# A session tile gated and scored in one step of nine, instead of over two steps of ten

## The chip, the cores and the metric

The kernel runs on one core of one Trainium2 chip. The metric is the time of one launch in device microseconds (us); it is given as the median of several runs of the same kernel.

## What is computed

The reference scores sessions of items against all items of a graph. The part that matters here is its second half:

```python
graph_item_embs = acc / (LAYERS + 1)                      # 12501 x 128, from two sparse products
combined = graph_item_embs[items] + item_features[items]
seq_hidden = take_along_axis(combined, alias_inputs)      # 1024 sessions x 50 places x 128
mask = (inputs != 0)
hs = sum(seq_hidden * mask, places) / sum(mask, places)
nh = tanh(concat([pos_b, seq_hidden]) @ w_1)
nh = sigmoid(nh @ glu1_w.T + glu1_b + (hs @ glu2_w.T)[:, None, :])
beta = nh @ w_2 * mask
sess_emb = sum(beta * seq_hidden, places)
scores = W_K * l2norm(sess_emb) @ l2norm(graph_item_embs).T   # 1024 x 12501, the output
```

The output is 51 MB of float32.

## The kernel before

The first 3.6 ms or so sort the 150,000 edges and run the two sparse products (gather rows, one-hot matrices, matmuls). The change does not touch them. Then the table of combined rows is stored to HBM, the rows are normalised and turned, and the **session stage** begins, which the change reorders.

**Tiles, slots and blocks.** The 1024 sessions are eight tiles of 128 (ST = 8). A tile has 50 places, in 13 groups (NG) of four, the last of two. Its scores are 25 blocks (OB) of 512 columns; five blocks (OG) fill a stage buffer, and each full buffer is stored by one DMA of 1280 KB. There are three stage buffers.

**Steps.** All engines walk through the same steps t = 0 to 9 (`session_steps`). In step t the kernel does three things side by side: it *turns* tile t (its 50 gathered places are transposed and go through the hidden layer to `nh`, and are summed into the mean `hs`), it *gates* tile t-1 (gate product, sigmoid, weights `beta`, weighted sum into the session vector), and it *scores* tile t-2 (25 matmuls against the table `total`, evacuation with a scale, stores). So step 8 only gates and scores, and step 9 only scores. A step has 13 slots g, and in each slot one group is turned, one is gated, and two score blocks are made.

**Who does what.** The order on each engine is written out by hand, and each engine executes it in order:
- GpSimd (POOL) issues the gathers, one indirect DMA per place (L574), 50 for a tile. There are two buffers `seq`; the gathers of tile t+1 go into the buffer of tile t-1, ten places at a time, as soon as VectorE's gating of those places has released them (`s_used`, L998).
- TensorE (PE): the transposes of a group (`turn`, L1225), the hidden product (L1233), the gate product (`gate_input`, L1241), the weighing with `w_2` (`weigh`, eight small matmuls for four places, L1253), the scores (L1210), and at the start of a step the transposes of session vector and mean (L1269, L1272).
- VectorE (DVE): adding a group's places to the mean (`gather_side`, L965), the weights (L989) and adding the places to the session (`gate_side`, L965), the gate input, product plus mean term, from PSUM (`gate_input`, L1008), the scores of every other block (L388), the mean at the end of a step (L1033), the session vector (L1041), its square and scale.
- ScalarE (ACT): the copy of the transposes (L1399), tanh (L1389), sigmoid (L1405), the other half of the score blocks (L386), the root (L1433) and the copy of the turned session vector (L1408).
- SyncE (SP) issues the 40 stores (L501). It issues store m once its five blocks are staged, then waits until store m-1 has landed and frees that buffer, and only then looks at store m+1:

```python
for q in range(pieces):
    ...
    sp.dma_start(...).then_inc(s_out[m % STAGES], 16)
    if m:
        landed(m - 1)
```

The gate product of one group has one PSUM bank (`ps_hid[0]`), so the next waits until VectorE has read it; the scores have two banks, the gate buffer and `ps_beta` two each.

Of the kernel before, what the change touches and what calls it, by code (L numbers as in the profile page):

```python
# [92 lines left out]
GL = 10  # L93
PIECES = 7
# [6 lines left out]
assert OB <= 2 * NG and OB == 5 * OG and NBLK % PIECES == 0 and ST % 2 == 0  # L101


def build(nc, x, out):
    ctx = ExitStack()
    with ctx:
# [256 lines left out]
        def score_blocks(g):  # L363

            return range(max(0, 2 * g - 2), min(2 * g, OB))
# [215 lines left out]
        def _(dve):  # L581
# [394 lines left out]
            def step(t, par, gated, c):  # L976
# [23 lines left out]
                def gate_input(g):  # L1000

                    l0, wl = SGS[g]
                    if g == 0:
# [5 lines left out]
                                      ps_hid[0][:, 0:wl * P].rearrange("p (l s) -> p l s", s=P),  # L1009
                                      hs_w.unsqueeze(1).to_broadcast([P, wl, P]), ALU.add).then_inc(s_zin, 1)  # L1010
                for g in range(NG):
                    if gated and g:
                        gate_input(g - 1)
                    if c:
                        for j in score_blocks(g):
                            evacuate_scores(dve, 0, c, j)
                    if first:
                        gather_side(g)
                    if gated and g > 1:
                        gate_side(g - 2)  # L1020
                if gated:
                    gate_input(NG - 1)
                if c:
                    for j in score_blocks(NG):
                        evacuate_scores(dve, 0, c, j)
                if first:
                    join(hs, s_hsl, t * NG)
                    dve.wait_ge(s_join, t + max(0, t - 1) + 1 if isinstance(t, int) else 2 * t)
                    dve.tensor_tensor(hs[:, 0, :], hs[:, 0, :], hs[:, 1, :], ALU.add).then_inc(s_hsum, 1)
                    dve.wait_ge(s_hsum, t + 1)  # L1030

                    wait(dve, s_ht, t)
                    dve.tensor_scalar(hs_n, hs[:, 0, :], cinv[:, bass.ds(t, 1)], None, ALU.mult).then_inc(s_hsn, 1)  # L1033
                if gated:
                    gate_side(NG - 2)
                    gate_side(NG - 1)
# [251 lines left out]
        def _(act):  # L1288
# [92 lines left out]
            def step(t, par, gated, c):  # L1381
# [42 lines left out]
                if gated:  # L1424
                    gates(NG - 1)
# [31 lines left out]
```

## Time and profile before

| | us |
|---|---|
| median of 3 runs | 4302.93 (4292.88 to 4308.22) |
| the profiled execution | 4286.47 |
| its span | 4284.7 |
| first gather of the session stage | 3591.4 |
| session stage, from the end of step 0 to the end of the span | 3667.8 to 4284.7 |

The profiled execution is 1.8 us longer than its span, and lies 16.5 us below the median of the runs. Busy times are the profile's; a matmul's end is modelled, so that adjacent matmuls overlap in the rows: the distance of two starts is what one costs its engine, the row's length is when its result is there. A landmark of each step is the mean's last instruction (L1033), which ends the turning of a tile.

### The profile page before, as it was taken

To read this page: it belongs to the slowest core of one execution; us is meant where nothing else is said; L and a number is where in the kernel's file an instruction comes from. 1 tells how busy PE (TensorE), PEld (TensorE's weight loads), DVE (VectorE), ACT (ScalarE), POOL (GpSimd) and SP (SyncE) were. 2 spreads that over 40 slices of the span, in tenths; PEclk is the share of its full clock that TensorE was granted. 3 is DMA by queue.
4 is the path that set the end of the run, shared out by engine and by line. 5 is a ranking of instruction groups with operands and counts; after the bars stand their busy time and mean duration, and the time that the engine had idled before them with its cause. 6 is when DMAs were issued, how large, how long until landed. Compare 5 with 4: busy or idle time off the path is not lost.

```text
span 4284.7 us, 86928 instructions
## 1 busy us (share of the span) xinstructions
PE 3093.9 (72%) x20226; PEld 2625.3 (61%) x20227; DVE 3335.8 (78%) x10596; ACT 1535.6 (36%) x4545; POOL 2718.9 (63%) x2771
## 2 busy tenths in 40 slices
PE   6969968995996799656456666656556554698888
PEld 4948857884886688655455555555555553354544
DVE  7979989998999899877777777877667666465665
ACT  6948926861883589000000000000000004454543
POOL 0066656656566566677677777777777775776640
PEclk9989989998998899998788888888888887888999
DMA  0011111111111111232432212222122123599993
GB/s 10 0 45 42 41 38 47 41 39 44 40 43 40 41 43 40 64 102 62 117 86 52 53 52 52 53 53 53 52 53 53 52 61 85 52 120 121 133 136 143
DMA packets 150574, 263.10 MB, mean 61 GB/s; under 512 B 48655, under 2 KB 101182, under 8 KB 145182
## 3 DMA queue, kind: packets, MB, share of 16 engines
q0 software_dynamic: 88000, 180.40, 22.9%
q1 hardware_dynamic: 7074, 51.86, 2.9%
q10 hardware_dynamic: 55228, 27.70, 2.3%
q8 instruction: 112, 1.84, 0.2%
q14 instruction: 160, 1.31, 0.1%
HBM read 195.73 MB, written 64.05 MB: 61 GB/s over the span
## 4 chain that ended last, share of the span: by engine, by line
POOL 27%; DVE 25%; issue 19%; PE 16%; DVEq 6%; DMA 6%; POOLq 0%; ACT 0%; ACTq 0%; SPq 0%
POOL arena L558 23%; DVE arena L828 8%; PE ps_app L1164 5%; DVE arena L796 4%; POOL arena L574 4%; DVE arena L751 3%; PE ps_val L1125 3%; DVEq L802 3%; DMA scores<-arena 2%; DMA arena<-combined_rows,idx 2%; DVE arena L758 2%; PE ps_app L1210 2%; PE ps_idx L1122 2%; DVEq L796 1%; DVEq L828 1%
## 5 line engine op out<-in xcount | busy, mean ns | idle before, releaser
L1164 PE MATMUL ps_app<-arena 128*128 x11520 | 1646.7, 304 | 813.9 <-DVE arena L828 408.3
L1164 PEld LDWEIGHTS ps_app<-arena 128*128 128x128 f32 x11520 | 1534.5, 215 | 935.2 <-issue 932.6
L558 POOL DMA_INDIRECT arena<-in_emb,arena x1175 | 1190.0, 1013 | 856.5 <-issue 344.0
L828 DVE TENSOR_TENSOR arena<-arena,ps_app 128x256 f32 x2880 | 1187.4, 412 | 341.2 <-PE ps_app L1164 291.7
L796 DVE TENSOR_SCALAR arena<-iota_r,arena 128x256 f32<-128x256 f32 x2880 | 1196.5, 417 | 234.2 <-issue 213.5
L558 POOL DMA_INDIRECT arena<-h_rows,arena x1175 | 1132.1, 964 | 376.5 <-issue 372.9
L1312 ACT ACTIVATE arena<-arena 125x128 bf16<-125x128 bf16 x3360 | 1065.5, 570 | 200.7 <-DVE arena L749 200.7
L1367 ACT ACTIVATE arena<-arena 128x128 f32 x70 | 20.6, 295 | 1869.1 <-ACTq L1360 1867.7
L1125 PE MATMUL ps_val<-arena 125*128 125x288 bf16 x3600 | 640.9, 287 | 0.0
L1122 PE MATMUL ps_idx<-arena 125*128 125x288 bf16 x2400 | 496.1, 288 | 42.9 <-ACT arena L1312 42.3
L574 POOL DMA_INDIRECT arena<-combined_rows,idx x400 | 387.5, 969 | 182.9 <-issue 116.7
L1125 PEld LDWEIGHTS ps_val<-arena 125*128 125x128 bf16 x3600 | 416.4, 116 | 32.1
L1122 PEld LDWEIGHTS ps_idx<-arena 125*128 125x128 f16 x2400 | 270.7, 116 | 73.4 <-issue 40.5
L751 DVE TENSOR_SCALAR arena<-iota_t,arena 125x288 bf16<-125x288 bf16 x1200 | 277.3, 295 | 0.0
L965 DVE SCALAR_TENSOR_TENSOR arena<-arena 128x128 f32<-128x128 f32 x736 | 210.2, 347 | 61.2 <-PE ps_idx L1225 33.5
L1210 PE MATMUL ps_app<-arena 128*128 128x512 f32 (+1 forms) x400 | 207.1, 642 | 22.8 <-DVE arena L388 21.6
L1299 ACT ACTIVATE arena<-arena,base_h 125x240 f32<-125x240 bf16 x255 | 101.7, 482 | 332.2 <-issue 224.7
L1405 ACT ACTIVATE arena<-arena,gb 128x512 f32<-128x512 f32 (+1 forms) x104 | 73.5, 707 | 192.3 <-DVE arena L1008 192.1
L1253 PEld LDWEIGHTS ps_app<-w,arena 128*128 128x128 f32 x800 | 109.9, 200 | 44.4 <-issue 40.5
L1078 PE MATMUL ps_rank<-arena,ident 125*125 125x240 f32 x170 | 52.2, 472 | 104.6 <-DVE arena L648 104.6
L1210 PEld LDWEIGHTS ps_app<-arena 128*128 128x128 f32 x400 | 72.8, 203 | 87.8 <-issue 47.1
L749 DVE TENSOR_TENSOR arena<-iota_q,arena 125x512 bf16<-125x512 bf16 x300 | 126.0, 420 | 0.0
(224 smaller groups left out, 2003.5 us busy)
## 6 DMA issues: line engine op xcount, KB each, us to landing
scores<-arena SPq DMA_DIRECT2D x32, 1280.0 KB, 18.0
arena<-in_emb,arena POOLq DMA_INDIRECT x1175
arena<-h_rows,arena POOLq DMA_INDIRECT x1175
scores<-arena SPq DMA_DIRECT2D x8, 1130.5 KB, 21.8
arena<-combined_rows,idx POOLq DMA_INDIRECT x400, 14.6
h_rows<-arena ACTq DMA_DIRECT2D x7, 896.0 KB, 4.8
combined_rows<-arena ACTq DMA_DIRECT2D x7, 896.0 KB
arena<-in_emb ACTq DMA_DIRECT2D x6, 896.0 KB
```

Source lines behind the costliest of these rows:

```text
L558: pool.indirect_dma_start(out=gath[:, at:at + D], out_offset=None, in_=table[:, :], in_offset=bass.IndirectOffsetOnAxis(ap=idx_s[:, TG0[k] ...
L574: pool.indirect_dma_start(out=seq[par][:, l, :], out_offset=None, in_=comb[:, :], in_offset=bass.IndirectOffsetOnAxis(ap=idx50[:, par, l:l ...
L751: dve.tensor_scalar(oht[e, n, u, 0:cap], iota_t[e, 0:cap], tf[e, bass.ds(at0 + u, 1)], None, ALU.is_equal)
L796: return dve.tensor_scalar(hot[:, n, u, :], iota_r[:], row_s[:, at], val_s[:, at], ALU.is_equal, ALU.mult)
L802: dve.load(bins[n], tab_w[:, bass.ds(half, W // 2)])
L828: ins = dve.tensor_tensor(part, part, ps_app[n][:, u, :], ALU.add)
L965: ins = dve.scalar_tensor_tensor(out=sums[:, u, :], in0=rows[:, l0 + u, :], scalar=weights(l0 + u), in1=sums[:, u, :], op0=ALU.mult, op1=A ...
L1122: pe.matmul(ps_idx[:, 0:cap], ohi[0:EP, n, m * P:m * P + P, u], o, start=False, stop=False, skip_group_check=True)
L1125: ins = pe.matmul(ps_val[:, 0:cap], ohv[0:EP, n, m * P:m * P + P, u], o, start=False, stop=False, skip_group_check=True)
L1164: ins = pe.matmul(ps_app[b][:, u, r * P:r * P + P], hot[:, b, u, r * P:r * P + P], gath[:, bass.ds(offs[u], D)], start=True, stop=True)
L1210: pe.matmul(ps_score[b][:, 0:w], sess_t[:, par, :], total[:, at:at + w], start=True, stop=True).then_inc(s_sc[b], 1)
L1312: ins = act.activation(ohv[e, n, m * P:m * P + P, u], ohq[e, n, :, u], ACT.Copy, scale=v[e, at])
```

## The change

The steps become nine: in step t tile t is turned, and tile t-1 is gated **and** scored. In slots 0 to 6 two groups are gated per slot, in slot 7 the session vector is finished, and in slots 8 to 12 five score blocks per slot are made. Three orders within a slot change with it. On TensorE the weighing of the last slot's two groups now stands ahead of this slot's transposes, and the two gate products at the slot's end. On VectorE the order is gather_side(g), gate_side(2g-2), gate_side(2g-1), gate_input(2g), gate_input(2g+1). On ScalarE the root and the copy of the session vector move to slot 8, and the sigmoids go behind the tanh. The gate product gets a second PSUM bank, `ps_z[1]`, which is the first score bank. The diff, without the removed loops (they stand in the code above):

```diff
@@ -91,6 +91,10 @@
+GATED = -(-NG // 2)
+SCORED = GATED + 1
+PER = 5
...
@@ -349,6 +353,8 @@
+        ps_z = [ps_hid[0], ps_score[0]]
...
@@ -357,12 +363,16 @@
         def session_steps(eng, step):
-            for t in range(ST + 2):
-                step(t, t % 2, 1 <= t <= ST, (t // 2 - 1, t % 2) if t >= 2 else None)
+            for t in range(ST + 1):
+                step(t, t % 2, t >= 1, ((t - 1) // 2, (t - 1) % 2) if t >= 1 else None)
         def score_blocks(g):
-            return range(max(0, 2 * g - 2), min(2 * g, OB))
+            return range(min(OB, max(0, PER * (g - SCORED))), min(OB, max(0, PER * (g - SCORED + 1))))
+
+        def gate_groups(g):
+
+            return range(max(0, 2 * g), min(2 * g + 2, NG))
         def score_block(c, j):
...
@@ -1006,45 +1016,19 @@
                     dve.tensor_tensor(gate[:, ((1 - par) * NG + g) % 2, 0:wl * P].rearrange("p (l s) -> p l s", s=P),
-                                      ps_hid[0][:, 0:wl * P].rearrange("p (l s) -> p l s", s=P),
+                                      ps_z[g % 2][:, 0:wl * P].rearrange("p (l s) -> p l s", s=P),
                                       hs_w.unsqueeze(1).to_broadcast([P, wl, P]), ALU.add).then_inc(s_zin, 1)
...
+                def finish_session():
...
+                def session_scale():
...
+                    if first:
+                        gather_side(g)
+                    if gated:
+                        for j in gate_groups(g - 1):
+                            gate_side(j)
+                        for j in gate_groups(g):
+                            gate_input(j)
+                        if g == GATED:
+                            finish_session()
+                        if g == SCORED:
+                            session_scale()
+                        for j in score_blocks(g):
+                            evacuate_scores(dve, 0, c, j)
+                if first:
+                    join(hs, s_hsl, t * NG)
+                    dve.wait_ge(s_join, 2 * t + 1)
+                    dve.tensor_tensor(hs[:, 0, :], hs[:, 0, :], hs[:, 1, :], ALU.add).then_inc(s_hsum, 1)
+                    dve.wait_ge(s_hsum, t + 1)
+                    wait(dve, s_ht, t)
+                    dve.tensor_scalar(hs_n, hs[:, 0, :], cinv[:, bass.ds(t, 1)], None, ALU.mult).then_inc(s_hsn, 1)
+                if first and t + 2 <= ST:
+                    fill_session(t + 2, par)
...
@@ -1205,6 +1213,7 @@
                 b, n, at, w = score_block(c, j)
                 if j == 0:
                     pe.wait_ge(s_sstc, 2 * i + par + 1)
+                    pe.wait_ge(s_zin, (2 * i + par + 1) * NG)
                 pe.wait_ge(s_scev[b], n)
                 pe.matmul(ps_score[b][:, 0:w], sess_t[:, par, :], total[:, at:at + w],
...
@@ -1237,8 +1246,12 @@
                     l0, wl = SGS[g]
                     pe.wait_ge(s_tanh, (t - 1) * NG + g + 1)
-                    wait(pe, s_zin, (t - 1) * NG + g)
-                    pe.matmul(ps_hid[0][:, 0:wl * P], g1_t[:], nh[:, l0 * P:(l0 + wl) * P], start=True,
+                    wait(pe, s_zin, (t - 1) * NG + max(g - 1, 0))
+                    if g == 1:
+
+                        b, n, _, _ = score_block(c, next(j for j in range(2) if score_block(c, j)[0] == 0))
+                        pe.wait_ge(s_scev[b], n)
+                    pe.matmul(ps_z[g % 2][:, 0:wl * P], g1_t[:], nh[:, l0 * P:(l0 + wl) * P], start=True,
                               stop=True).then_inc(s_z, 1)
                 def weigh(g):
...
@@ -1254,34 +1267,30 @@
                                         start=True, stop=True)
                     ins.then_inc(s_bt, 1)
                 for g in range(NG):
+                    if gated:
+                        for j in gate_groups(g - 1):
+                            weigh(j)
                     if first:
                         turn(g)
                     if first and g:
                         hidden(g - 1)
+                    if gated and g == SCORED:
+
+                        pe.wait_ge(s_sess, t)
+                        pe.transpose(ps_sess, sess_n, ident[:]).then_inc(s_sst, 1)
                     if gated:
+                        for j in score_blocks(g):
+                            scores(c, j)
                     if gated and g == 0:
                         pe.wait_ge(s_hsn, t)
                         pe.transpose(ps_mean, hs_n, ident[:]).then_inc(s_ht, 1)
                         pe.wait_ge(s_htc, t)
                         pe.matmul(ps_hw, g2_t[:], hs_t, start=True, stop=True).then_inc(s_hw, 1)
+                    if gated:
+                        for j in gate_groups(g):
+                            gate_input(j)
                 if first:
                     hidden(NG - 1)
             session_steps(pe, step)
         @block.scalar
...
@@ -1403,34 +1412,28 @@
                     act.wait_ge(s_zin, (t - 1) * NG + g + 1)
                     z = gate[:, ((1 - par) * NG + g) % 2, 0:wl * P]
                     act.activation(z, z, ACT.Sigmoid, bias=gb[:]).then_inc(s_gate, 1)
                 if gated:
                     act.wait_ge(s_ht, t)
                     act.activation(hs_t, ps_mean, ACT.Copy).then_inc(s_htc, 1)
                     act.wait_ge(s_hw, t)
                     act.activation(hs_w, ps_hw, ACT.Copy).then_inc(s_hwc, 1)
                 for g in range(NG):
+                    if gated and g == SCORED:
+                        act.wait_ge(s_ss, t)
+                        act.activation(root[:, 1 - par:2 - par], ss[:, 1 - par:2 - par], ACT.Sqrt).then_inc(s_root, 1)
+                        act.wait_ge(s_sst, t)
+                        act.activation(sess_t[:, 1 - par, :], ps_sess, ACT.Copy).then_inc(s_sstc, 1)
                     if first:
                         copy(g)
                     if first and g:
                         hidden(g - 1)
+                    if gated:
+                        for j in gate_groups(g):
+                            gates(j)
+                        for j in score_blocks(g):
+                            evacuate_scores(act, 1, c, j)
                 if first:
                     hidden(NG - 1)
             act.sem_inc(s_scev[1], 1)
             session_steps(act, step)
```

## Rows read from the trace of the kernel before

**Rows 1.** Windows by step: length; busy PE, PEld, DVE, ACT, POOL; PEclk, DMA share, GB/s.
```profile
3632.70:3667.80 35.10, 20.96 (x73) 11.22 (x74) 14.82 (x53) 20.26 (x58) 26.57 (x29) 0.85 0.40 52
3667.80:3741.80 74.00, 52.39 (x207) 31.33 (x205) 36.82 (x123) 31.75 (x85) 56.32 (x59) 0.84 0.64 52
3741.80:3814.20 72.40, 66.72 (x258) 38.79 (x259) 48.15 (x150) 39.42 (x96) 54.95 (x58) 0.90 0.86 114
3814.20:3888.60 74.40, 66.26 (x256) 38.44 (x257) 47.98 (x150) 38.93 (x94) 55.38 (x58) 0.89 0.94 112
3888.60:3981.80 93.20, 69.65 (x260) 39.67 (x259) 48.20 (x151) 40.21 (x98) 52.15 (x55) 0.85 0.94 125
3981.80:4047.10 65.30, 64.29 (x256) 37.72 (x255) 47.72 (x149) 38.63 (x93) 42.24 (x45) 0.93 0.96 146
4047.10:4113.50 66.40, 61.05 (x261) 36.03 (x260) 48.17 (x151) 39.56 (x97) 50.45 (x53) 1.00 0.96 127
4113.50:4195.20 81.70, 67.98 (x255) 39.11 (x255) 48.08 (x150) 38.82 (x94) 16.97 (x18) 0.87 0.74 125
4195.20:4253.20 58.00, 49.46 (x185) 26.82 (x185) 36.93 (x108) 21.76 (x35) 0.00 (x0) 0.92 0.31 128
4253.20:4284.70 31.50, 26.16 (x51) 9.04 (x51) 9.65 (x17) 9.16 (x15) 0.00 (x0) 0.93 0.50 210
```

**Rows 2.** Timeline of PE, one slot of step 5: start, length, instruction.
```profile
4011.86 1.96 PE L1210 MATMUL ps_app<-arena 128*128 128x512 f32 x4
4013.66 0.60 PE L1225 MATMUL ps_val<-ident,arena 128*128 128x128 f32 x4
4014.09 1.02 PE L1233 MATMUL ps_rank<-arena,w1b 128*128 128x512 f32 x2
4014.96 1.02 PE L1241 MATMUL ps_rank<-arena,g_t 128*128 128x512 f32 x2
4015.81 0.95 PE L1253 MATMUL ps_app<-w,arena 128*128 128x1 f32 x8
4016.62 0.68 PE L1210 MATMUL ps_app<-arena 128*128 128x512 f32 x1
```

**Rows 3.** Timeline of DVE, the same slot.
```profile
4012.03 0.16 DVE L989 TENSOR_TENSOR arena<-ps_app,arena 128x4 f32<-128x4 f32 x1 [0.82 <-PE ps_app L1253]
...
4013.29 0.68 DVE L1008 TENSOR_TENSOR arena<-ps_rank,arena 128x512 f32<-128x512 f32 x1
4013.89 0.74 DVE L388 TENSOR_SCALAR arena<-ps_app,rsc 128x512 f32<-128x512 f32 x1
4014.55 1.14 DVE L965 SCALAR_TENSOR_TENSOR arena<-arena 128x128 f32<-128x128 f32 x4
```

**Rows 4.** The instruction that makes the session vector, by its line.
```profile
L1041 DVE TENSOR_TENSOR arena<-arena x8: 291/291/292, 3744.6 to 4252.7; 128x128 f32<-128x128 f32 x8
```

**Rows 5.** Timeline, one slot of step 8, the sigmoid and what follows it.
```profile
4217.62 0.72 ACT L1405 ACTIVATE arena<-arena,gb 128x512 f32<-128x512 f32 x1 [3.01 <-DVE arena L1008]
...
4218.66 0.95 PE L1253 MATMUL ps_app<-w,arena 128*128 128x1 f32 x8
...
4219.65 0.16 DVE L989 TENSOR_TENSOR arena<-ps_app,arena 128x4 f32<-128x4 f32 x1 [1.41 <-PE ps_app L1253]
```

**Rows 6.** Timeline of ACT at the boundary of steps 4 and 5.
```profile
3981.77 1.28 ACT L1433 ACT_TABLE_LOAD   x1
```

**Rows 7.** Timeline of PE at the end of step 4, at the low clock.
```profile
3975.85 1.92 PE L1233 MATMUL ps_rank<-arena,w1b 128*128 128x512 f32 x2
```

**Rows 8.** The line that issues the gathers of the session stage.
```profile
L574 POOL DMA_INDIRECT arena<-combined_rows,idx x400: 938/944/1430, 3591.4 to 4134.7; - x134
```

**Rows 9.** The line that issues the stores: issue to landing.
```profile
DMA to landing us min/median/max: 4.1/18.1/39.0
```

**Rows 10.** Chain that ended last, stretch of step 4: start, length, what; three stores.
```profile
3866.39 34.20 DMA scores<-arena
...
3935.36 35.52 DMA scores<-arena
```

More of the change, by code:

```diff
@@ L100 @@
 assert NB % PIECES == 0 and (TAIL * W * RING >= CAPS[-1] - TG[-1] - NB // PIECES) and PIECES > 1
-assert OB <= 2 * NG and OB == 5 * OG and NBLK % PIECES == 0 and ST % 2 == 0
+assert OB <= PER * (NG - SCORED) and OB == 5 * OG and NBLK % PIECES == 0 and ST % 2 == 0
 def build(nc, x, out):
@@ L1008, in gate_input @@
                     dve.tensor_tensor(gate[:, ((1 - par) * NG + g) % 2, 0:wl * P].rearrange("p (l s) -> p l s", s=P),
-                                      ps_hid[0][:, 0:wl * P].rearrange("p (l s) -> p l s", s=P),
+                                      ps_z[g % 2][:, 0:wl * P].rearrange("p (l s) -> p l s", s=P),
                                       hs_w.unsqueeze(1).to_broadcast([P, wl, P]), ALU.add).then_inc(s_zin, 1)
[L1011 to L1036, printed above, removed]
+                def finish_session():
                     join(sess, s_sel_l, (t - 1) * NG)
-                    dve.wait_ge(s_join, min(t + 1, ST) + t if isinstance(t, int) else 2 * t + 1)
+                    dve.wait_ge(s_join, 2 * t)
                     wait(dve, s_sst, t - 1)
@@ L1044, in step @@
                                              op1=ALU.mult, accum_out=ss[:, 1 - par:2 - par]).then_inc(s_ss, 1)
-                if first and not (isinstance(t, int) and t + 2 > ST):
-                    fill_session(t + 2, par)
-                if gated:
+                def session_scale():
                     r = rsc[:, 1 - par:2 - par]
@@ L1054, in step @@
                     dve.tensor_scalar(r, r, W_K, None, ALU.mult).then_inc(s_rsc, 1)
+                for g in range(NG):
+                    if first:
[20 more added lines that the diff above has]
+                    fill_session(t + 2, par)
             dve.sem_inc(s_scev[0], 1)
@@ L1214, in step @@
                 first = not (isinstance(t, int) and t >= ST)
-                half = t // 2 if isinstance(t, int) else c[0] + 1
+                half = t // 2
                 def turn(g):
@@ L1256, in step @@
                 for g in range(NG):
-                    if c:
-                        for j in score_blocks(g):
-                            scores(c, j)
+                    if gated:
+                        for j in gate_groups(g - 1):
+                            weigh(j)
                     if first:
@@ L1414, in step @@
                 for g in range(NG):
-                    if gated and g:
-                        gates(g - 1)
-                    if c:
-                        for j in score_blocks(g):
-                            evacuate_scores(act, 1, c, j)
+                    if gated and g == SCORED:
[3 more added lines that the diff above has]
+                        act.activation(sess_t[:, 1 - par, :], ps_sess, ACT.Copy).then_inc(s_sstc, 1)
                     if first:
```

23 lines of the change are left out of this document (removed).

## The prediction

> **What bounds the kernel now.** I cut the session stage into its steps, at the instruction that ends each tile's mean, and read the windows first [rows 1]. Two things are to be seen. In steps 5 and 6 TensorE is busy 64.3 of 65.3 us and 61.1 of 66.4 us: these steps are TensorE's. The other full steps do the same work in 72.4 to 93.2 us, at a DMA share of 0.74 to 0.96: there TensorE also waits, for gathers that land late and for a stage buffer whose store has not landed. VectorE has 48 us of work in every full step, far from its limit. The seven steps 1 to 7 take 4195.2 - 3667.8 = 527.4 us, 75.3 each. Step 8 (58.0 us) and step 9 (31.5 us) are a drain of 89.5 us without turning.
>
> Then the timelines of one slot of step 5 [rows 2, 3]. Distances between starts on TensorE: two score blocks 1.80 us (0.90 each), transposes 0.43, hidden product 0.87, gate product 0.85, weighing 0.81; together 4.76, and 13 of them are 61.9 of the 66.4 us of step 6. TensorE never waits in this slot, because each thing it needs was made a slot earlier: sigmoid and weighing of a group lie two slots behind its product, and the scores fill whatever gap is left.
>
> **Removed: one drain step.** After the last turning, before has steps 8 and 9. After, it has one step that gates tile 7 and then scores it. Scoring alone is as in step 9: the session vector is made at 4252.7 [rows 4] and the span ends at 4284.7, 32.0 us. Gating alone is costed below at 37 us. So the drain goes from 89.5 to 69 us: **-20.5 us**. The total of work is unchanged.
>
> **Moved: the gating, two groups per slot.** This is what I think decides. The scores, which filled TensorE's gaps, are gone from slots 0 to 7, and the orders within a slot now form one loop through three engines in which nearly nothing overlaps. Starting from the sigmoid of the last slot's second group:
> - sigmoid 0.72 us [rows 5];
> - weighing: from the sigmoid's end (4217.62 + 0.72 = 4218.34) to VectorE's start on the result (4219.65), 1.31 us [rows 5];
> - the transposes stand behind the weighing on TensorE, 0.43 [rows 2], and VectorE's gather_side(g) stands ahead of its gate_sides and waits for them;
> - gather_side 1.14 [rows 3];
> - two gate_sides, each 4013.29 - 4012.03 = 1.26 [rows 3]: 2.52;
> - two gate inputs, 0.60 to the next start and 0.68 to the result [rows 3]: 1.28, and about 0.04 to hand over, as in [rows 5].
>
> The sum is 7.44 us, and I take **7.5 us per gate slot**. TensorE's own work in it is 2 x 0.81 + 0.43 + 0.87 + 2 x 0.85 = 4.6 us, so it idles nearly 3 us in each. The hidden product and the two gate products lie beside VectorE's 3.7 us of sums and cost nothing; were that cover gone they would cost 2.6.
>
> The second PSUM bank is needed for the two products to run back to back; it is the first score bank, free by then, since all scores of the tile before were evacuated in the slots before: I cost the two new waits (its first use, and score block 0 on all gate inputs) at nothing, covered by slot 7; at worst, one evacuation, 0.74 [rows 3], per step.
>
> **A full step after.** Slots 0 to 5, six times 7.5: 45 us. (Slot 0 has no gate_sides, 2.5 us less, but in it the mean goes through TensorE and ScalarE and back before the first gate input; that way isn't shown alone in a row. At nothing it gives 42.5, at the whole boundary of step 6, 66.4 - 61.9 = 4.5 us, it gives 47; I take the middle.) Slots 6 and 7 finish groups 10 to 12 and the session vector: transposes 0.43, gather_side 1.14, two gate_sides 2.52, a half-size input and sigmoid 0.7, then weighing, gather_side, half a gate_side (1.31 + 1.14 + 0.63) and some 1.6 for sum, transpose and copy: 9.5 us. Slots 8 to 12: 0.43 + 0.87 + 5 x 0.90 = 5.8 us each, 29 us, bound by TensorE. That is 83.5. The root now sits in slot 8, and the load of its table (1.28 us, [rows 6]) and back falls among tanh and evacuations instead of at the boundary: one can hide, so between 0 and 2.6, I take 0.5. **84 us at the full clock**, against 66.4.
>
> **The clock.** Steps 1 to 8 ran at a mean granted clock of 0.84 to 1.00 [rows 1], so part of the time at the lower of the two levels, 1.2 GHz. At the end of step 4, after a wait of TensorE, the hidden product has a length of 1.92 instead of 1.02 us [rows 7, 2]. If a whole step ran so, the score slots would double (+29 us) and the gate slots become TensorE's (twice 4.6 plus the sigmoid and input that stay in the loop, some +2.4 each, 14 us): 43 us. A clock of 0.93 is a low share of 14%, +6 us; a clock of 1.00 is 0. I take +3. **87 us a step.**
>
> **The drain.** Without turning, the loop is 0.72 + 1.31 + 2.52 + 1.28 + 0.04 = 5.9 us, or 5.1 if the first gate_side lies beside the second weighing (0.81). At 5.5, six slots are 33 us, the finish 4: 37, used above.
>
> **The sum.** Step 0 ends at 3667.8. In step 1 the scores of tile 0 come one step earlier; gathers of tile 1 are in time (now its turning ends at 3741.8, and 3667.8 + 87 is later). The end is 3667.8 + 7 x 87 + 69 = 4345.8 us, 61 us behind the span of 4284.7. The profiled execution (4286.47) lies 16.5 us under the median 4302.93; the difference is added to the median: **4364 us, slower by 1.4%**. A difference under 0.3% (13 us) couldn't be told from no change.
>
> What the slower steps give back is counted already: step 2 issued 58 gathers in 72.4 us without a pause [rows 1], 1.25 us each of which 0.944 busy [rows 8], so a tile takes POOL 62 us, so at 87 us a step POOL and the late landings of now (527.4 against 7 x 66.4 = 464.8, 62.6 us) no longer decide.
>
> Bounds: with slot 0 at its low end, clock 1.00, and the transposes hidden (-0.43 six times) a step is 79 us, and with the drain's loop at 5.1 the drain is 66: 3667.8 + 7 x 79 + 66 = 4287, +2 us, some 4305. With clock 0.88 and one exposed table load, 84 + 10 + 1.3 = 95 us: 4402, +117, some 4420.
>
> **Rivals.**
> 1. **Faster: the loop overlaps, TensorE stays the bound.** The price is the drain alone: steps as now, 3667.8 + 527.4 + 69 = 4264, -20.5, thus 4282 us. For it: VectorE's whole work (48 us) is far below a step, and the second bank lets products run ahead. Against it: every edge of the loop is an in-order queue or a wait in the code. The point from which it decides: steps of (4284.7 - 69 - 3667.8) / 7 = 78.3 us, a gate slot of some 6.5 instead of 7.5 us. Chance 0.07; 0.03 that it just balances.
> 2. **Stores pace the scoring.** Five buffers now fill in 29 us instead of a whole step, and SP lets two stores be under way. Issue to landing is 18.1 us in the median and 39.0 at most [rows 9], three in the chain of step 4 took 34 to 35.5 [rows 10]. At 18.1 one store per 9 us makes the scoring 45 instead of 29 us, +16 in seven steps: 4364 + 112 = 4476 us. Against it: these landings come from a stretch in which the DMA share is 0.94 to 0.96, and a step of 87 us leaves more room for the same bytes. In the Trainium skill, "DMA: Bandwidth & Descriptors", "Queues, rings and completion order", each DMA engine takes turns between its queues packet by packet; by that rule a store isn't kept behind queued gathers, its landing would come down towards the shortest of the row, 4.1, and this rival would cost 0. The trace doesn't agree in full, as the 34 us show. Chance 0.10.
> 3. **The clock falls.** The idle 3 us in each gate slot could bring steps like 1 or 4, with a clock of 0.85: a low share of 30%, +13 instead of +3, 97 us a step, 4364 + 70 = 4434 us. "TensorE: Matmul & The Clock Gate" in the Trainium skill ("What's actually happening") says that the throttled level is the default and activity releases it; by that rule a TensorE with more idle time gets less clock. Step 1 (busy 52 of 74 us, clock 0.84) agrees, but step 8 (49 of 58 us, 0.92) much less. Chance 0.10.
>
> That the change doesn't do what it says isn't a case: the order is written out by hand, and the loop over nine steps is in the diff. The forecast itself has 0.70.
>
> **The numbers.** Slower: 0.70 + 0.10 + 0.10 = 0.90; within 0.3%: 0.03; faster: 0.07. The range goes from 4310 (the lower bound, rounded into it) to 4430, nearly all of the clock's case; what it leaves out is rival 1 and rival 2.
>
> **What would show it.** After: L1033 comes eight times, some 85 to 90 us apart. In slots 1 to 5 the transposes of two neighbouring slots are 7.5 us apart, TensorE waits before the weighing for the sigmoid, and VectorE waits for the transposes. In slots 8 to 12 they are 5.8 to 6 us apart. POOL's waits grow and the DMA share falls below 0.9; the stores land in bursts of five, each under 12 us. From the last L1033 to the end there are 66 to 72 us. I am wrong if steps are under 78 us (rival 1), if the score slots are 9 us with evacuations waiting for a free stage (rival 2), or if the clock of a step is at 0.85 (rival 3).

## The result, and the profile after

The kernel after takes **4402.6 us** in the median of 4 runs (4397.6 to 4408.7), the kernel before 4299.8 in 4 of its own. The ratio is **1.024**, with an interval of 1.022 to 1.026: slower by some 103 us. The forecast was 4364, slower by 1.4%; the direction and the loop held, the size did not.

First the windows by step, as in [rows 1]: length, busy PE, PEld, DVE, ACT, POOL, then clock, DMA share, GB/s. Steps 1 to 7, then the last step.

```profile
3671.50:3769.20 97.70, 84.55 (x264) 43.39 (x262) 49.25 (x151) 44.98 (x101) 73.95 (x78) 0.79 0.74 87
3769.20:3875.60 106.40, 78.11 (x256) 41.38 (x256) 48.67 (x150) 43.19 (x96) 61.12 (x65) 0.81 0.94 114
3875.60:3965.40 89.80, 79.38 (x256) 41.89 (x256) 49.07 (x150) 43.12 (x96) 47.87 (x50) 0.83 0.50 99
3965.40:4056.40 91.00, 73.67 (x256) 39.87 (x256) 48.35 (x151) 43.09 (x96) 47.41 (x50) 0.89 0.68 116
4056.40:4147.70 91.30, 79.40 (x256) 41.95 (x256) 48.99 (x150) 43.11 (x96) 47.68 (x50) 0.83 0.50 103
4147.70:4240.70 93.00, 75.28 (x256) 41.87 (x256) 48.30 (x150) 43.06 (x96) 47.52 (x50) 0.87 0.70 114
4240.70:4332.10 91.40, 79.35 (x252) 41.60 (x252) 49.04 (x151) 43.15 (x96) 0.00 (x0) 0.81 0.17 71
4332.10:4405.10 73.00, 60.13 (x180) 29.77 (x180) 35.16 (x96) 21.35 (x32) 0.00 (x0) 0.80 0.25 104
```

VectorE's work per step is the same as before, 48 to 49 us, ScalarE's grows by 4 (one more table load a step, 1.28 us, is a third of it); the full steps are 90 to 106 us instead of 65 to 93. The DMA share has fallen from 0.94 to 0.96 to 0.5 to 0.7 in steps 3 to 6. TensorE is "busier" (74 to 79 us in steps 3 to 7, against 61 in step 6 of before at a clock of 1.00) with the same number of matmuls, because the granted clock is lower, 0.79 to 0.89 in steps 1 to 7. The drain is 73.0 us instead of 89.5.

Where in a step? Step 5 splits at the instruction that makes the session vector: gate phase, then score phase, same columns:

```profile
4056.40:4114.50 58.10, 47.94 (x175) 28.93 (x175) 32.97 (x112) 22.99 (x53) 29.52 (x32) 0.75 0.33 65
4114.50:4147.70 33.20, 31.46 (x82) 13.02 (x81) 16.03 (x39) 20.12 (x45) 18.16 (x19) 0.97 0.78 171
```

The clock is low in the gate phase (0.75; in step 4, 0.84) and high in the score phase (0.97). The gate phase's slots, on TensorE's timeline (start, length, instruction, idle time before it):

```profile
4079.84 1.09 PE L1234 MATMUL ps_idx<-ident,arena 128*128 128x128 f32 x4
4080.72 1.92 PE L1242 MATMUL ps_rank<-arena,w1b 128*128 128x512 f32 x2
...
4084.14 1.81 PE L1254 MATMUL ps_app<-arena,g_t 128*128 128x512 f32 x2
4086.26 1.05 PE L1266 MATMUL ps_app<-w,arena 128*128 128x1 f32 x8 [0.31 <-ACT arena L1414]
...
4088.40 0.63 PE L1234 MATMUL ps_val<-ident,arena 128*128 128x128 f32 x4
...
4094.42 2.20 PE L1266 MATMUL ps_app<-w,arena 128*128 128x1 f32 x16 [1.11 <-ACT arena L1414]
4096.48 1.09 PE L1234 MATMUL ps_idx<-ident,arena 128*128 128x128 f32 x4
```

The transposes (L1234) are 8.56 and 8.08 us apart. TensorE waits for the sigmoid (L1414) before it weighs, and the hidden product (L1242) has 1.92 us, the length of the low clock in [rows 7]. The two slots are not alike. In the second, part of which runs at the high clock, TensorE waits 1.11 us for the sigmoid. In the first, all matmuls up to the second gate product (4084.14) run at the low clock, TensorE waits 0.31 us only, and VectorE in its turn waits for that product, as the first of the following lines shows; the others are VectorE in the second slot:

```profile
4085.99 0.69 DVE L1018 TENSOR_TENSOR arena<-ps_app,arena 128x512 f32<-128x512 f32 x1 [0.53 <-PE ps_app L1254]
...
4089.08 1.14 DVE L975 SCALAR_TENSOR_TENSOR arena<-arena 128x128 f32<-128x128 f32 x4 [2.39 <-PE ps_val L1234]
...
4092.92 0.69 DVE L1018 TENSOR_TENSOR arena<-ps_rank,arena 128x512 f32<-128x512 f32 x1 [0.21 <-DVE arena L975]
4093.53 0.68 DVE L1018 TENSOR_TENSOR arena<-ps_app,arena 128x512 f32<-128x512 f32 x1
```

In the second slot it waits 2.39 us for the transposes, then works through all its sums in one piece, and at 4094.21 hands the second gate input to the sigmoid for which TensorE is waiting. This is the loop of the prediction, edge by edge. In the first slot, at the low clock, the gate products that the prediction had beside VectorE's sums lie in the loop as well. In the score phase slots are 6.1 us: 4128.77 to 4134.87, with ten matmuls in 4.80 us, 0.96 us a block instead of 0.90 as in [rows 2]:

```profile
4128.77 0.60 PE L1234 MATMUL ps_val<-ident,arena 128*128 128x128 f32 x4
...
4130.07 4.96 PE L1219 MATMUL ps_app<-arena 128*128 128x512 f32 x10
4134.87 0.60 PE L1234 MATMUL ps_idx<-ident,arena 128*128 128x128 f32 x4
```

Step 2 is longer than the others: in its last slot TensorE waits 13.2 us for a stage buffer, as a store takes 28.64 us to land. From the chain that ended last:

```profile
3842.58 28.64 DMA scores<-arena
```

### The profile page after: what moved, and what is told of

Read it like the earlier page. It is cut to its first block, busy times and chain, and to the rows that moved or that the text cites. A ratio compares the mean times of both kernels' runs of the same rounds, so it can differ in the third digit from the quotient of the medians.

```text
span 4405.1 us, 86935 instructions
## 1 busy us (share of the span) xinstructions
PE 3193.3 (72%) x20226; PEld 2661.5 (60%) x20227; DVE 3343.0 (76%) x10596; ACT 1562.8 (35%) x4552; POOL 2720.7 (62%) x2771
## 4 chain that ended last, share of the span: by engine, by line
DVE 27%; POOL 25%; PE 19%; issue 18%; DVEq 6%; ACT 3%; DMA 2%; POOLq 0%; ACTq 0%; SPq 0%
POOL arena L568 24%; DVE arena L838 7%; DVE arena L806 4%; PE ps_app L1172 4%; PE ps_app L1219 3%; DVE arena L761 3%; DVE arena L975 2%; DVEq L812 2%; PE ps_app L1266 2%; PE ps_val L1133 2%; DVE arena L768 2%; PE ps_idx L1130 2%; POOL arena L584 1%; DVEq L806 1%; PE ps_rank L1242 1%
## 5 line engine op out<-in xcount | busy, mean ns | idle before, releaser
L584 POOL DMA_INDIRECT arena<-combined_rows,idx x400 | 384.9, 962 | 274.3 <-DVEq L1008 129.2
L1219 PE MATMUL ps_app<-arena 128*128 128x512 f32 (+1 forms) x400 | 197.9, 617 | 24.6 <-DVE arena L398 13.2
L398 DVE TENSOR_SCALAR arena<-ps_app,rsc 128x512 f32<-128x512 f32 (+1 forms) x100 | 73.9, 739 | 142.5 <-PE ps_app L1219 128.6
L1266 PE MATMUL ps_app<-w,arena 128*128 128x1 f32 x800 | 117.3, 273 | 76.8 <-ACT arena L1414 76.6
L1242 PE MATMUL ps_rank<-arena,w1b 128*128 128x512 f32 (+1 forms) x208 | 141.5, 771 | 14.9 <-ACT arena L1398 14.6
```

What stands on the lines that cost most here:

```text
L584: pool.indirect_dma_start(out=seq[par][:, l, :], out_offset=None, in_=comb[:, :], in_offset=bass.IndirectOffsetOnAxis(ap=idx50[:, par, l:l ...
L1219: pe.matmul(ps_score[b][:, 0:w], sess_t[:, par, :], total[:, at:at + w], start=True, stop=True).then_inc(s_sc[b], 1)
L1266: ins = pe.matmul(ps_beta[g % 2][:, l:l + 1], gate[:, n, (l - l0) * P:(l - l0 + 1) * P], w2[:], start=True, stop=True)
```

## The experiments

Each is a version of the kernel after or before; ratios are to the kernel before on the same chip. The kernel before measured 4292 to 4316 us on the chips used, so the ratios are compared, 0.001 being 4.3 us. The kernel after itself gave 1.0242 on one chip and 1.0261 on another; a distance of 0.002 between two versions on different chips says little. "Slot distance" is that of two neighbouring slots' transposes.

**VectorE's order, first step** (after):

```diff
-                    if first:
-                        gather_side(g)
                     if gated:
                         for j in gate_groups(g - 1):
                             gate_side(j)
+                    if first:
+                        gather_side(g)
+                    if gated:
                         for j in gate_groups(g):
                             gate_input(j)
```

> After, with one order changed on VectorE: in a slot the two gate_sides come ahead of gather_side, so that VectorE no longer waits for the slot's transposes before it works on the weights. Theory (the loop of sigmoid, weighing, transposes, VectorE's sums and gate inputs sets the gate slot): the transposes' 0.43 us and the wait for them leave the loop, and the first gate_side lies beside the second weighing; gate slots 1.1 us shorter, six slots in seven steps, 30 to 46 us less than after, 4357 to 4373 us. Rival (TensorE at the low clock sets the slot): under 15 us. Rival (DMA and stores set the steps): no change.

Measured: 4352.4 us, ratio 1.0137 (1.0115 to 1.016), 45 us less than after's 1.0242 and 53 less than its 1.0261. This is the upper end of what the loop predicts or a little more, three times what the clock rival allows. Its steps 3 to 7 take 80 to 87 us instead of 90 to 93.

**VectorE's order, second step**: gate_sides, gate inputs, and gather_side last.

```diff
-                    if first:
-                        gather_side(g)
                     if gated:
                         for j in gate_groups(g - 1):
                             gate_side(j)
                         for j in gate_groups(g):
                             gate_input(j)
+                    if first:
+                        gather_side(g)
```

> After, with VectorE's order in a slot: gate_sides, gate inputs, gather_side. Theory of the loop: gather_side (1.14 us) leaves the loop as well, which is then 0.72 + 1.31 + 2.52 + 0.60 + 0.04 = 5.2 us against 7.5, near VectorE's own 4.9 and TensorE's 4.6 us of work; 60 to 90 us less than after, 4312 to 4342 us. With TensorE's idle time gone the clock of a full step should rise from 0.83 to 0.9. Rival (the low clock is the cause and no consequence of the waits): 20 us less or fewer, the clock stays at 0.83.

Measured: 4336.3 us, ratio 1.0098 (1.0077 to 1.012), 62 to 70 us less than after, at the lower end of the expected. In step 4 the slot distances are of two kinds, 5.7 us where the clock is high and 7.4 where it is low in part; in step 5 they lie between 6.1 and 8.6. A slot of 7.4 us in step 5, and the start of the next:

```profile
4039.89 0.63 PE L1235 MATMUL ps_idx<-ident,arena 128*128 128x128 f32 x4
...
4043.46 1.34 PE L1255 MATMUL ps_app<-arena,g_t 128*128 128x512 f32 x2
4045.21 2.18 PE L1267 MATMUL ps_app<-w,arena 128*128 128x1 f32 x16 [0.41 <-ACT arena L1415]
4047.25 0.88 PE L1235 MATMUL ps_val<-ident,arena 128*128 128x128 f32 x4
```

Only 0.41 of the 7.36 us is a wait: with the loop short enough, what is left is TensorE's own work at the granted clock, which in this step has a mean of 0.90. So moving one call on VectorE took 62 to 70 of the 103 us away. Not all of that is the loop by itself: with part of TensorE's waits part of the low clock went too (0.83 in step 5 of after, 0.90 here), and the two can't be told apart in this run.

**The clock by itself** (after, with matmuls that nobody reads):

```diff
                         for j in gate_groups(g):
                             gate_input(j)
+                        if g == 1:
+                            pe.wait_ge(s_scev[1], ...)
+                        if 1 <= g < GATED:
+                            for _ in range(2):
+                                pe.matmul(ps_score[1][:, 0:OBW], g1_t[:], total[:, 0:OBW], start=True, stop=True)
```

> After, with two more matmuls of 512 columns behind the gate products in slots 1 to 6 of each gated step, into a score bank that is free then; nobody reads them, the output is the same. They add 1.7 us of TensorE work per slot at the full clock, into an idle gap of some 3 us. Theory that the idle gaps let the clock fall and that this costs part of the gate slot (8.2 measured against 7.5 forecast): the clock of a full step rises from 0.83 towards 0.95, gate slots go to 7.5 us, 15 to 35 us less than after in spite of the added work. Rival (the loop alone, the clock does not matter in it): no change or up to 10 us more. Rival (the clock stays low with the added work): 30 us more or above, since 3.4 us of slow matmuls do not fit into the gap.

Measured: 4379.2 us, ratio 1.0205 (1.0182 to 1.0229): 0.0037 to 0.0056 under the two measurements of after, 16 to 24 us *less* with 83 more us of matmuls in the stage (12 a step, 0.86 us each, in eight gated steps). Step 5, gate and score phase, to be set against the two rows of after above:

```profile
4039.80:4094.90 55.10, 48.43 (x199) 28.32 (x199) 32.84 (x112) 23.00 (x53) 27.93 (x30) 0.91 0.38 81
4094.90:4127.30 32.40, 30.71 (x81) 12.72 (x81) 16.03 (x39) 19.91 (x45) 19.30 (x21) 1.00 0.82 161
```

The clock of the gate phase went from 0.75 to 0.91 and the phase from 58.1 to 55.1 us; the whole step from 91.3 to 87.5. Slot distances are 7.8 to 8.2 us, not the 7.5 expected: that is the loop at a clock near the full one. What a high clock gives after is thus about 4 us a step, at the least, as the clock of this gate phase is still not 1.00.

**Stores taken out of after**:

```diff
-                    sp.dma_start(out[t * P:t * P + P, q * OG * OBW:q * OG * OBW + w],
-                                 stage[m % STAGES][:, 0:w]).then_inc(s_out[m % STAGES], 16)
+                    sp.dma_start(out[t * P:t * P + P, q * OG * OBW:q * OG * OBW + 64],
+                                 stage[m % STAGES][:, 0:64]).then_inc(s_out[m % STAGES], 16)
```

> After, with each of the 40 stores writing 64 columns of its buffer instead of up to 2560: the rest of the scores is left out of the output. Takes the stores' DMA work and their late landing away and leaves all the rest. Theory of the loop: only the 13 us wait for a free buffer in step 2, and up to 5 us at the very end, go: 15 to 25 us less than after, the other steps stay at 90 to 93 us. Rival (stores pace the scoring, or DMA load slows the steps): all steps shorter, 60 us or more in all.

Measured: 4385.3 us, ratio 1.021 (1.0186 to 1.0233), 14 to 22 us less than the two measurements of after. Step 2 fell from 106.4 to 91.4 us, the others stayed between 90 and 94. Stores do not pace the scoring, with the exception of step 2.

**The same cut in before** (same two lines):

> The kernel before, with each of the 40 stores writing 64 columns of its buffer: the rest of the scores is left out of the output. It shows what stores and DMA load cost the kernel before, to be set against the 17 us that the same cut gave in the kernel after. Theory (before lost some 62 us to late landings and late gathers, and the longer steps of after had absorbed most of it): 40 to 80 us less than before, steps 2 to 7 at 65 to 70 us each. Rival (late gathers alone, from POOL's 62 us a tile): under 20 us.

Measured: 4249.8 us, ratio 0.9854 (0.9839 to 0.9869), 66 us less; steps 2 to 7 take 64 to 72 us. The full stores cost the kernel before 66 us and the kernel after 14 to 22: the longer steps give back 44 to 52 us that were lost to DMA. Without stores, the reordering would look worse: 1.021 / 0.985 = 1.036. What was not expected is the landing of the small stores of 32 KB; before with full stores it is in [rows 9]:

```profile
DMA to landing us min/median/max: 1.5/17.1/31.5
```

A store of a fortieth of the bytes takes 17.1 us in the median. It is the gathers that hold it up: the 11 stores of the last two steps, where no gather is left, land in 1.5 us in the median, and the same small stores in the kernel after, whose gathers land sooner, in 2.2. The stores of steps 2 to 6 of this run, number, size and median us to landing:

```profile
scores<-arena SPq DMA_DIRECT2D x24, 32.0 KB, 21.1
```

In the Trainium skill, "DMA: Bandwidth & Descriptors", "Queues, rings and completion order", each DMA engine takes turns between its queues packet by packet; by that rule a small store would wait for a few packets of the gathers only. These rows don't agree with it. In these steps, 343.3 us, the queue of the stores has 3384 packets, 3384 / 24 = 141 a store and some nine per engine. The queue of the gathers has 8204, which take 89.7% of the 16 engines' time: 0.897 x 16 x 343.3 us / 8204 = 0.60 us each; nine turns would be 5.4 us (an estimate from these rows), and the median is 21.1.

**Both remedies together** (gather_side last, and one unread matmul in slots 1 to 6):

> The version with gather_side last in VectorE's slot, and one more unread matmul of 512 columns behind the gate products in slots 1 to 6. In that version the gate slots last 5.7 us where the clock is high and 7.4 us where it is low, in turns. Theory (with the loop shortened, what is left of the gate slot's excess is the clock): slots of 5.8 to 6.0 us throughout, gate phases at a clock above 0.9 instead of 0.84, 40 to 55 us less than 4336, thus 4281 to 4296 us, level with the kernel before. Rival (the matmul's 0.86 us only adds to a TensorE that has no room): 4336 to 4360 us.

Measured: 4335.3 us, ratio 1.0041 (1.0025 to 1.0057), against 1.0098 without the matmul: 25 us less, not 40 to 55. One slot of step 5, and the start of the next:

```profile
4044.55 0.63 PE L1235 MATMUL ps_val<-ident,arena 128*128 128x128 f32 x4
...
4048.45 1.93 PE L1267 MATMUL ps_app<-w,arena 128*128 128x1 f32 x16
4050.24 0.63 PE L1235 MATMUL ps_idx<-ident,arena 128*128 128x128 f32 x4
```

The slot takes 5.69 us, like the three behind it, with no wait at all and every matmul at the high clock, and the step 75.5. The missing part went elsewhere. From the chain that ended last, and the windows of steps 2 and 5:

```profile
3810.61 33.05 DMA scores<-arena
```

```profile
3758.80:3856.60 97.80, 72.84 (x268) 38.83 (x268) 49.17 (x150) 43.42 (x96) 70.40 (x74) 0.88 0.94 102
...
4031.00:4106.50 75.50, 70.42 (x268) 37.41 (x268) 49.28 (x151) 43.21 (x96) 47.84 (x50) 0.98 0.98 127
```

Steps 2 and 3 take 97 to 98 us and wait some 20 us each for a stage buffer. This is rival 2 of the prediction, in two of seven steps, where in after it came in one; steps 4, 5 and 7 take 73 to 77 us.

**Stores taken out of that version:**

> The version with gather_side last and one unread matmul per gate slot, each store writing 64 columns only: the rest of the scores is left out of the output. Theory (what this version lacks is the waiting for stage buffers, 50 us in its trace): 40 to 60 us less than 4335, all steps at 73 to 76 us, a ratio of 0.990 to 0.995 to the kernel before with its full stores. Against the kernel before with the same narrow stores (ratio 0.985) it should then be level or slower by up to 1%. Rival (late gathers take the place of the stores): ratio above 1.000.

Measured: 4277.4 us, ratio 0.996 (0.9945 to 0.9974), 35 us less than with full stores by the ratios; a little under the expected 40 to 60, and 1.1% slower than before with the same narrow stores (0.9854). Steps 2 and 5:

```profile
3756.00:3831.80 75.80, 70.34 (x268) 37.40 (x268) 49.10 (x150) 43.38 (x96) 57.52 (x61) 0.98 0.98 54
...
3982.40:4057.30 74.90, 70.43 (x268) 37.45 (x268) 49.43 (x151) 43.31 (x96) 47.29 (x50) 0.98 0.47 45
```

With the loop shortened, the clock kept up and the stores taken out, the nine-step schedule runs at 75 us a step, with one exception in seven (step 1, 82). Its seven steps take 534 us, those of before with narrow stores 487: 47 us more, and the drain gives 16 back (71 against 87). So no version of the nine steps pays here. It isn't shown that the order of work by itself can't: the clock is kept up at a price, six unread matmuls of 0.86 us a step in slots in which TensorE has no wait, 5.2 us a step and 36 of the 47 us. What the shortened loop would take at this clock without them no run shows.

**Three stores under way**, in before and in the version with both remedies:

```diff
-                    if m:
-                        landed(m - 1)
+                    if m > 1:
+                        landed(m - 2)
+            landed(ST * pieces - 2)
             landed(ST * pieces - 1)
```

> The kernel before, with SyncE waiting for the landing of store m-2 instead of m-1 after it has issued store m: up to three stores are under way. Theory (in the kernel before, steps 2 to 4 and 7 are longer than 66 us because landings of up to 39 us hold back stage buffers): part of the 33 us of waiting for a free buffer goes, 5 to 25 us less. Rival (the waits come from the DMA engines' load, and one more store under way only lengthens each landing): within 5 us of the kernel before.

> The version with gather_side last and one unread matmul per gate slot, and with SyncE waiting for store m-2 instead of m-1. In that version slot 12 of steps 2, 3 and 6 still waits 21.5, 21.7 and 6.8 us for a stage buffer. Theory (with bursts of five stores, the fourth and fifth are held by the limit of two under way): 10 to 30 us less, ratio to the kernel before 0.996 to 1.001. Rival (as in the kernel before, where the third store under way gave nothing: the landing itself, behind queued gathers, is what lasts): ratio 1.002 to 1.006 as without it.

Measured: 0.9995 (0.9985 to 1.0005) for the first, 1.0064 (1.005 to 1.0078) for the second, against 1.0041 without, so level or a little slower. Both rivals: nothing is gained. In before the landings grew from a median of 18.1 to 23.2 us; in the other version they did not (17.3 and 14.9 in the median, 37.5 and 39.3 at most). The number of stores that may be under way isn't the limit.

**Copy ahead of root in slot 8** (after), and **after once more** on another chip:

```diff
-                        act.wait_ge(s_ss, t)
-                        act.activation(root[:, 1 - par:2 - par], ..., ACT.Sqrt).then_inc(s_root, 1)
                         act.wait_ge(s_sst, t)
                         act.activation(sess_t[:, 1 - par, :], ps_sess, ACT.Copy).then_inc(s_sstc, 1)
+                        act.wait_ge(s_ss, t)
+                        act.activation(root[:, 1 - par:2 - par], ..., ACT.Sqrt).then_inc(s_root, 1)
```

> After, with ScalarE's order at the start of slot 8 turned round: the turned session vector is copied first, then the root is taken, so that the table load for the root no longer stands ahead of the copy on which the scores wait. Theory (slot 8 is 9.6 us instead of 6.1 because of the chain from the session vector through ScalarE): 0 to 1.3 us less in each of seven steps, 4393 to 4402 us, below what can be told with certainty; the first score starts 1 us earlier behind the session vector. Rival (the root is later now and the evacuations wait for the scale): no change or up to 10 us more.

> The kernel after, unchanged, on the chip of these runs, since the time of the kernel before differs by 0.5% between chips: its ratio to before should be 1.022 to 1.027 again. Then the version with the copy first (1.0275) is level or slower by up to 0.5%; if it is 1.027 here, the order of copy and root had no effect at all.

Measured: after again 1.0261 (1.0244 to 1.0277); the copy first 1.0275 (1.0259 to 1.0292), level with it or slower by some 6 us, so the expected gain did not come. The first rows are after's slot 8, the second this version's: ScalarE's timeline, and behind it TensorE's first wait among the scores:

```profile
4113.72 1.14 ACT L1398 ACTIVATE arena<-ps_rank,pos_w 128x128 f32<-128x128 f32 x4 [1.11 <-PE ps_rank L1242]
4114.88 1.28 ACT L1423 ACT_TABLE_LOAD   x1
4116.18 0.20 ACT L1423 ACTIVATE root<-ss 128x1 f32<-128x1 f32 x1
4116.96 0.28 ACT L1425 ACTIVATE arena<-ps_app 128x128 f32<-128x128 f32 x1 [0.58 <-PE ps_app L1280]
...
4120.81 0.70 PE L1219 MATMUL ps_app<-arena 128*128 128x512 f32 x1 [0.43 <-ACT arena L396]
```

```profile
4043.93 0.28 ACT L1423 ACTIVATE arena<-ps_app 128x128 f32<-128x128 f32 x1 [1.39 <-PE ps_app L1280]
4044.23 1.28 ACT L1425 ACT_TABLE_LOAD   x1
...
4049.30 3.03 PE L1219 MATMUL ps_app<-arena 128*128 128x512 f32 x6 [3.05 <-ACT arena L396]
```

In after the load runs while ScalarE would have waited for TensorE's transpose anyway (still 0.58 us of wait behind it). Put behind the copy it is exposed, and the evacuations, which need the scale, come later: TensorE waits 3.05 us for the first of ScalarE's, instead of 0.43. Whether this is the 6 us is open: the step that waits for a stage buffer, step 2, takes 118.2 us here and 106.4 and 108.2 in the two traces of after.

The Trainium skill, "ScalarE: Activation LUTs", "What ACT_TABLE_LOAD costs", has about 1283 ns for the load and about 1380 ns more for a drain at every switch to another set. These rows agree with the load, 1.28 us, and not with the drain: the load starts 0.02 us behind the end of the activation before it, and the root 0.02 us behind the load.

**Where before loses its DMA time** (before, with other rows gathered, so the scores are others):

```diff
-                dve.tensor_copy(idx50[:, par, :], idx_f[:, t, :] ...).then_inc(s_sidx, 1)
+                dve.tensor_scalar(idx50[:, par, :], iota_r[:, 0:L], 200.0, iota_g[:], ALU.mult,
+                                  ALU.add).then_inc(s_sidx, 1)
```

> The kernel before with other session indices: the 50 gathers of a tile read row 200 l + 4 p + 3 for place l and session p, the same for all tiles, instead of the items of the sessions; the scores are therefore others. In the reference's inputs most item numbers lie above the table and are clamped to its last row, so that some three of four reads of a gather fetch one and the same row. Same number of gathers, of bytes and of stores. Theory (reads of one row by all DMA engines at once make a gather's packets long, and this is why the kernel before loses 60 us to late gathers and stores): gathers land in 3 to 5 us instead of 14.6 in the median, stores in under 10 instead of 18.1, the full steps at 65 to 69 us, 30 to 60 us less than before. Rival (number and size of packets set the DMA engines' load, wherever they read): within 10 us of the kernel before.

Measured: 4217.4 us, ratio 0.981 (0.9793 to 0.9826), 82 us less, more than expected. The gathers' landings, of before, of after (with the same rows as before) and of this version, then this version's stores, and its windows of steps 1 and 2:

```profile
DMA to landing us min/median/max: 3.1/14.6/42.8
```

```profile
DMA to landing us min/median/max: 3.0/4.0/23.9
```

```profile
DMA to landing us min/median/max: 2.4/2.6/5.9
```

```profile
DMA to landing us min/median/max: 4.1/4.9/6.6
```

```profile
3671.23:3743.30 72.07, 50.89 (x206) 29.94 (x204) 36.37 (x123) 31.75 (x84) 54.85 (x57) 0.86 0.19 52
3743.30:3806.80 63.50, 62.11 (x260) 36.45 (x261) 47.98 (x150) 39.09 (x96) 48.34 (x50) 0.97 0.40 135
```

The same number and size of transfers: the gathers land in 2.6 us instead of 14.6, the DMA share falls from 0.86 to 0.40 in step 2, and the full steps are TensorE's, at 63.5 to 64.7 us. Step 1 has no store in it: 57 gathers make a share of 0.19, where 59 made 0.64 in before [rows 1]. So which rows are read makes most of a gather's DMA time in this kernel. That it is the one row read again and again is the likely part of it, and not shown apart: the new rows are also evenly spaced and the same for every tile. And the same rows alone don't make a landing late: in after they are the reference's, too, and the median is 4.0 us.

## Why the prediction was right in kind and short in size

**The loop** was right, shown by the timelines of after and by the two orders of VectorE: shortening it gave 45 and 62 us back, against after's 1.0242. Its price was at least 0.3 us too low per slot, 7.8 to 8.2 measured at a clock near the full one against 7.5. One part of it failed: that the hidden product and the gate products lie beside VectorE's sums and cost nothing holds at the high clock, and not in the slots that run at the low one. There TensorE's waits are short: 0.5 to 1.9 us in slots 1 to 6 of step 5, where nearly 3 were foreseen.

**The clock** came out at nearly the forecast price, and by luck: +3 us a step was taken, the unread matmuls gave back 3.8 (91.3 to 87.5). The clock was expected at 0.93 to 1.00, and the sign named for rival 3, a step at 0.85, did appear: five of seven steps are at 0.79 to 0.83, the others at 0.87 and 0.89. At the prediction's own price, 43 us for a wholly low step, a clock of 0.83 is a low share of 34% and 15 us. That price was too high: 29 of the 43 were the score slots, whose clock stayed at 0.97, and a gate slot at half low clock takes 8.1 to 8.6 us, as part of the slower matmuls falls into TensorE's waits. Two errors of about the same size cancel.

**The full step at the full clock is the step that was mis-sized**: 84 us in the prediction, about 87 in the version with unread matmuls, whose step 5 has a clock of 0.94. There slots 0 to 5 take 46.6 us (45 foreseen), slots 6 and 7 take 8.1 (9.5), and slots 8 to 12 take 32.6 (29). In step 5 of after they are 49.0, 8.7 and 33.3, slot 8 alone 9.2 and the others 5.8 to 6.1. The largest part, at either clock, is the five score slots, which were counted as TensorE's work alone. Slot 8 also holds the way of the session vector through TensorE and ScalarE and one exposed table load, the one back to tanh behind the copy; in the others a block costs 0.96 us instead of 0.90, and in steps 3 to 6 the weight loads of the scores wait 45 us in all for evacuations. In all an ordinary step is 91.3 instead of 87 us, 30 us over seven steps.

**Stores pacing the scoring** had 0.10 as a rival and came true in one step, some 15 us, and went with the narrow stores; landings of after have a median of 7.0 us, but a longest of 28.6, where the prediction expected all under 12. The forecast and this rival are not exclusive; the price of one step's part should have been in the sum. The same holds for **step 1**, 6.4 us longer than the others: its first transposes wait for the gathers of tile 1, as they did before, and come 5.6 us behind the mean (3671.5), where those of step 5 come 0.6 ahead of it; the sum let them begin at once. From TensorE's timeline of after:

```profile
3677.08 1.09 PE L1234 MATMUL ps_val<-ident,arena 128*128 128x128 f32 x4 [2.87 <-DMA arena<-combined_rows,idx]
```

**The drain**: 73.0 instead of 69, at a clock of 0.80; it saved 16.5 us, not 20.5. The gating, up to the session vector at 4372.3, took 40.2 us instead of 37, and the scoring 32.8 instead of 32.

With 3.7 us by which step 0 ended later in this execution, 30 + 15 + 6.4 + 4 + 3.7 = 59 us are the span's distance from the forecast, 4405.1 against 4345.8. In the medians it is 39: the profiled execution of before lay 13 us below its median, that of after 4 above, and no forecast made from one execution can see that.

**Rival 1** is excluded: 78.3 us a step was the point, and after has none under 89. With full stores only the versions with both remedies get below it, the first in three of seven steps. **The relief of the DMA**, which the prediction named, is shown: 66 against 14 to 22 us for the same stores.

**The other signs** named ahead lie a little outside of what was said. The mean's last instruction (L1033, in after L1060) comes 90 to 106 us apart and not 85 to 90, the score slots are 6.1 us long and not 5.8 to 6, and the last stretch has 73.0 us and not 66 to 72. The DMA share is below 0.9 in all steps but step 2, and POOL's waits for a free buffer grew as foreseen, from 40.0 to 129.2 us.

## What to carry to other kernels

Before merging two pipeline stages into one step, write down the order of each engine's queue within a slot and follow one item round it. Work that had stood between producer and consumer as filler (here the scores) is part of the schedule; once it is gone, count the loop, not the busy times. And when one part of a loop is bound by TensorE in bursts, count what the bursts do to the buffers and stores behind them.

If a slower schedule seems to relieve the DMA engines, ask what made them busy: here other addresses, with the same bytes, took most of it away.

## What the runs showed of the hardware

Matmuls that nobody reads, put into TensorE's waits, made step 5 some 4 us shorter: the mean clock of its gate phase rose from 0.75 to 0.91.

Small stores of 32 KB landed in 21.1 us in the median in steps 2 to 6, while gathers were under way, and in 1.5 in the last two steps, where none were left.

Gathers of 128 rows of 512 bytes landed in 14.6 us in the median in before, where some three of four indices were the same row, and in 2.6 us when all were different; in after, with the same indices as in before, in 4.0. Why the landings of the same-row gathers were short in some steps (a DMA share of 0.50 in step 3 of after) and long in others was not settled.
